# Gate sums transposed by DMA, a third up bank, two key-factor buffers and a start by 128-row pieces

**Trace summary.** The page is one execution under the profiler, slowest core; times in us unless marked ns, Lnnn a source line. Parts: engine busy times, 40 slices in busy tenths (PEclk is TensorE's granted clock), DMA queues, the critical chain, the costliest instruction groups (busy, mean ns, idle before and its releaser), DMA issues.

```text
span 1323.0 us, 17544 instructions; the slowest of 8 cores (1312.7 to 1323.0 us)
## 1 busy us (share of the span) xinstructions
PE 1205.9 (91%) x5952; PEld 557.6 (42%) x5952; DVE 1014.4 (77%) x1223; ACT 670.3 (51%) x728; POOL 172.1 (13%) x250
## 2 busy tenths in 40 slices
PE   4979999965898998899999999999999999898975
PEld 2434444422343443344444444444444444343432
DVE  2753688868778896989788797978879797777742
ACT  0003699978554454454353545435354545656652
POOL 2001344423000000000000000000000002333321
PEclk9998999988899999999999999999999999999988
DMA  9993523264711104058010315801031580211002
GB/s 140 165 180 61 119 90 112 97 146 123 134 41 44 48 25 112 17 123 171 17 56 17 89 41 122 172 17 56 17 89 41 118 176 17 80 49 56 32 32 96
DMA packets 34887, 110.36 MB, mean 83 GB/s; under 512 B 3824, under 2 KB 3952, under 8 KB 29296
## 3 DMA queue, kind: packets, MB, share of 16 engines
q0 software_dynamic: 9360, 57.84, 23.1%
q1 hardware_dynamic: 25440, 51.40, 12.7%
HBM read 141.90 MB, written 16.78 MB: 120 GB/s over the span
## 4 chain that ended last, share of the span: by engine, by line
PE 76%; DVE 7%; issue 6%; ACT 6%; DMA 3%; another core or an unknown queue 0%; DVEq 0%; ACTq 0%; POOL 0%; SPq 0%; POOLq 0%
PE ps L462 15%; PE ps L475 15%; PE ps L494 14%; PE ps L498 14%; PE ps L381 8%; PE ps L400 3%; PE ps L407 3%; DMA xy_h<-arena 2%; PE ptr L509 2%; DVE arena L966 1%; DVE arena L961 1%; DMA arena<-u_pre 1%; DVE arena L953 1%; ACT arena L667 1%; PE ps L446 1%
## 5 line engine op out<-in xcount | busy, mean ns | idle before, releaser
L667 ACT ACTIVATE arena<-arena 128x4096 bf16<-128x4096 bf16 x64 | 231.2, 3612 | 194.3 <-DVE arena L961 194.3
L475 PE MATMUL ps<-arena 128*128 128x512 bf16 x1024 | 239.4, 391 | 31.4 <-ACT arena L671 31.4
L494 PE MATMUL ps<-arena 128*128 128x512 bf16 x1024 | 243.2, 380 | 3.1 <-ACT arena L671 3.1
L462 PE MATMUL ps<-arena 128*128 128x512 bf16 x1024 | 233.9, 387 | 12.8 <-ACT arena L663 12.8
L498 PE MATMUL ps<-arena 128*128 128x512 bf16 x1024 | 241.9, 379 | 0.0
L988 DVE TENSOR_TENSOR arena<-arena,ps 128x512 f32<-128x512 f32 x128 | 87.6, 685 | 118.1 <-PE ps L498 117.8
L475 PEld LDWEIGHTS ps<-arena 128*128 128x128 bf16 x1024 | 100.8, 100 | 156.1 <-issue 48.8
L936 DVE TENSOR_TENSOR arena<-arena 128x1024 bf16<-128x1024 uint16 x256 | 159.4, 686 | 0.0
L462 PEld LDWEIGHTS ps<-arena 128*128 128x128 bf16 x1024 | 100.8, 99 | 136.6 <-issue 24.2
L498 PEld LDWEIGHTS ps<-arena 128*128 128x128 bf16 x1024 | 100.2, 98 | 120.8
L494 PEld LDWEIGHTS ps<-arena 128*128 128x128 bf16 x1024 | 99.7, 98 | 120.1 <-issue 4.9
(11 more groups left out here) (95 smaller groups left out, 911.6 us busy)
## 6 DMA issues: line engine op xcount, KB each, us to landing
arena<-x1t_h SPq DMA_DIRECT2D x16, 1024.0 KB, 5.8
arena<-xy_h SPq DMA_DIRECT2D x64, 256.0 KB, 2.6
arena<-det POOLq DMA_DIRECT2D x8, 1024.0 KB, 13.0
arena<-u_tok SPq DMA_DIRECT2D x16, 512.0 KB, 3.7
arena<-wupt POOLq DMA_DIRECT2D x8, 1024.0 KB, 14.7
arena<-wdnt POOLq DMA_DIRECT2D x8, 1024.0 KB, 9.9
arena<-uem POOLq DMA_DIRECT2D x8, 1024.0 KB, 14.9
out<-arena POOLq DMA_DIRECT2D x16, 512.0 KB, 3.0
```

Source lines behind the costliest of these rows:

```text
L462: m = t.matmul(ps[h][:], x1T[n % 2][:, tt * D + kc * 128: tt * D + (kc + 1) * 128], half(wg, h)[:, kc * 512:(kc + 1) * 512], start=(kc == ...
L475: m = t.matmul(ps[2 + i % 2][:], half(wu, i // 4)[:, kc * 512 + (i % 4) * 128: kc * 512 + (i % 4 + 1) * 128], rhs[:, kc], start=(kc == 0), ...
L494: t.matmul(bank[:], hs[:, ic * CH + tt * 128: ic * CH + (tt + 1) * 128], half(wd, h)[:, ic * 512:(ic + 1) * 512], start=(ic == 0), stop=False)
L667: sc.activation(mw[q % 2], mw[q % 2], AF.Silu, scale=1.0 / XS).then_inc(s_silu, 1)
```

**Starting point.**

| what | value |
|---|---|
| median of 3 runs | 1323.26 us (1319.52 to 1364.73) |
| the profiled execution's own time | 1324.55 us |
| its span, slowest core (core 5) | 1323.0 us |
| TensorE busy | 1205.9 us (91%) |
| VectorE busy | 1014.4 us (77%) |
| ScalarE busy | 670.3 us (51%) |
| TensorE in the chain that ended last | 76% |
| ScalarE copies of the 64 transposed sums from `ptr` | 65.5 us (1024 ns each) |

**Reference program.**

```python
bu = einsum('bld,nd->lbn', u, Bmat)                 # states: x = a*x + bu, a = -softplus(A_diag)
y = einsum('lbn,on->blo', xs, Cmat) + einsum('bld,od->blo', u, Dmat)
x1 = layernorm(u + nan_to_num(layernorm(gelu(y))*ln_gamma + ln_beta))
sim = einsum('pbthn,hkpn->pbthk', q, keys)          # q = x1 @ W_q.T
...
scores, pk = top_k(all_scores, 8)
w = silu(einsum('btd,bthkd->bthk', x1, de) * softmax(scores))
experts_states = einsum('bthk,bthkd->btd', w, ue)
dense = einsum('bti,di->btd', silu(einsum('btd,id->bti', x1, W_up)), W_down)
out = layernorm(x1 + dense + experts_states)
```

**Patch.** The transposes of `stok` leave TensorE and ScalarE: SyncE issues a DMA that transposes each [128, 1024] tile into `sT`. The PSUM bank that held them is now the third of the up products' banks, in turn. The key factors get a second buffer. The first chunk of states is computed by contraction pieces of 128 rows: Bmat and the chunk's input are loaded in eight pairs of pieces, and each pair is multiplied into all eight PSUM banks; the later `u_pre` chunks use eight banks too. The last six output stores are issued by SyncE instead of GpSimd. The order of the cycles' matmuls is otherwise kept.

```diff
+    def transpose_gates(sp, q):
+        sp.wait_ge(s_stok, q + 1)
+        if q >= 6:
+            sp.wait_ge(s_outp, out_after(q - 6))
...
+        sp.dma_start_transpose(sT[q % 6].rearrange("p (k c) -> p k c", k=KC), stok[q % 2]).then_inc(s_sT[q % 6], 16)
...
             for t in range(4):
-                q = 4 * n + t + 3
-                if q < 4 * NCY:
-                    sp.wait_ge(s_arg, q - 2)
-                    load_xy(sp, q)
+                q = 4 * n + t
+                if q > 0:
+                    transpose_gates(sp, q - 1)
+                if q + 3 < 4 * NCY:
+                    sp.wait_ge(s_arg, q + 1)
+                    load_xy(sp, q + 3)
+        transpose_gates(sp, 4 * NCY - 1)
+        for i in range(NT - 6, NT):
+            store_out(sp, i, s_out_sp)
...
-    xyo = at(201, 1024, U16)
+    xyo = [at(201, 1024, U16), at(205, 1024, U16)]
...
+    up_bank = lambda idx: ps[(2, 3, 7)[idx % 3]]
...
-        load_bmt(g, 0)
-        load_uT(g, 0)
-        for j in range(1, 4):
-            load_bmt(g, j)
+        for kc in range(KC):
+            load_piece(g, kc)
...
+    def load_piece(g, kc):
+        g.dma_start(bmt_s[:, kc * D:(kc + 1) * D], bmt[kc]).then_inc(s_bmt[kc], 16)
+        g.dma_start(uT[0][:, kc * CH:(kc + 1) * CH], u_pre[0][:, kc * CH:(kc + 1) * CH]).then_inc(s_u0[kc], 16)
...
+    def pe_bu_first(t):
+        for kc in range(KC):
+            t.wait_ge(s_bmt[kc], 16)
+            t.wait_ge(s_u0[kc], 16)
+            for n in range(KC):
+                m = t.matmul(ps[n][:], bmt_blk(kc, n), uT[0][:, kc * CH:(kc + 1) * CH],
+                             start=(kc == 0), stop=(kc == KC - 1))
+                if kc == KC - 1:
+                    m.then_inc(s_bu, 1)
...
-    def pe_str(t, q):
-        t.wait_ge(s_stok, q + 1)
-        if q == 0:
-            t.wait_ge(s_trev, NT)
-        else:
-            t.wait_ge(s_sT, q)
-        for ec in range(KC):
-            m = t.transpose(ptr[:, ec * 128:(ec + 1) * 128], stok[q % 2][:, ec * 128:(ec + 1) * 128], id_b[:])
-        m.then_inc(s_str, 1)
...
-    def act_sT(sc, q):
-        sc.wait_ge(s_str, q + 1)
...
-        sc.activation(sT[q % 6], ptr[:], AF.Copy).then_inc(s_sT, 1)
```

More of the change, by code:

```diff
@@ L46, in build_nc @@
     brow = dt("brow", [1, D], F32, "ExternalInput")
-    bmt = dt("bmt", [4, 128, KC * 256], F32, "ExternalInput")
+    bmt = dt("bmt", [KC, 128, D], F32, "ExternalInput")
     cmt = dt("cmt", [128, KC * D], F32, "ExternalInput")
@@ L64, in build_nc @@
     sem = lambda n: ctx.enter_context(nc.semaphore(n))
-    arena = sb("arena", [128, 205 * 512], BF16)
+    arena = sb("arena", [128, 207 * 512], BF16)
     def at(kb, cols, d_):
@@ L99, in build_nc @@
     rden = at(200.875, 4, F32)
-    xyo = at(201, 1024, U16)
+    xyo = [at(201, 1024, U16), at(205, 1024, U16)]
     junk = at(203, D, BF16)
-    xyo_x, xyo_y, xyo_t = xyo[:, 0:512], xyo[:, 512:768].bitcast(BF16), xyo[:, 768:1024]
     bn2 = [at(200 + i / 16, 12, F32) for i in range(2)]
@@ L122, in build_nc @@
     st2 = [sb("st2%d" % i, [128, 16], F32) for i in range(4)]
-    ps = [ctx.enter_context(nc.psum_tensor("ps%d" % i, [128, 512], F32)) for i in range(7)]
-    ptr = ctx.enter_context(nc.psum_tensor("ptr", [128, 1024], BF16))
-    pre_bank = [ps[0], ps[1], ps[2], ps[3]]
+    ps = [ctx.enter_context(nc.psum_tensor("ps%d" % i, [128, 512], F32)) for i in range(8)]
+    ptr = ps[7][:].bitcast(BF16)
+    up_bank = lambda idx: ps[(2, 3, 7)[idx % 3]]
     s_vec, s_gb, s_id, s_wq, s_keys = sem("s_vec"), sem("s_gb"), sem("s_id"), sem("s_wq"), sem("s_keys")
-    s_bmt = [sem("s_bmt%d" % i) for i in range(4)]
+    s_bmt = [sem("s_bmt%d" % i) for i in range(KC)]
+    s_u0 = [sem("s_u0%d" % i) for i in range(KC)]
     s_cmt, s_dmt = sem("s_cmt"), sem("s_dmt")
@@ L139, in build_nc @@
     s_x1st = [sem("s_x1st0"), sem("s_x1st1")]
-    s_xyst = sem("s_xyst")
+    s_xyst = [sem("s_xyst0"), sem("s_xyst1")]
     s_wg = [sem("s_wg0"), sem("s_wg1")]
@@ L149, in build_nc @@
                                             sem("s_outp"), sem("s_acc"))
-    s_mask, s_arg, s_silu, s_pair, s_stok, s_str, s_sT = (sem("s_mask"), sem("s_arg"), sem("s_silu"), sem("s_pair"),
-                                                          sem("s_stok"), sem("s_str"), sem("s_sT"))
-    s_ln2, s_fin, s_out = sem("s_ln2"), sem("s_fin"), sem("s_out")
+    s_mask, s_arg, s_silu, s_pair, s_stok = (sem("s_mask"), sem("s_arg"), sem("s_silu"), sem("s_pair"),
+                                                  sem("s_stok"))
+    s_sT = [sem("s_sT%d" % i) for i in range(6)]
+    s_ln2, s_fin, s_out, s_out_sp = sem("s_ln2"), sem("s_fin"), sem("s_out"), sem("s_out_sp")
     s_mhalf, s_first, s_second, s_ls, s_root2, s_ls2, s_small2 = (
@@ L227, in sync_all @@
             for t in range(4):
-                q = 4 * n + t + 3
-                if q < 4 * NCY:
-                    sp.wait_ge(s_arg, q - 2)
-                    load_xy(sp, q)
+                q = 4 * n + t
[7 more added lines that the diff above has]
+            store_out(sp, i, s_out_sp)
+        sp.wait_ge(s_out_sp, 16 * 6)
     def store_x1t(sp, i):
@@ L235, in store_x1t @@
         sp.dma_start(x1t_h[i], stage[i % 2]).then_inc(s_x1st[i % 2], 16)
+    def transpose_gates(sp, q):
+        sp.wait_ge(s_stok, q + 1)
+        if q >= 6:
+            sp.wait_ge(s_outp, out_after(q - 6))
+        elif q == 0:
+            sp.wait_ge(s_x1st[0], 16 * 8)
+            sp.wait_ge(s_x1st[1], 16 * 8)
+            sp.wait_ge(s_sims, NT)
+        sp.dma_start_transpose(sT[q % 6].rearrange("p (k c) -> p k c", k=KC), stok[q % 2]).then_inc(s_sT[q % 6], 16)
     def store_xy(sp, i):
@@ L239, in store_xy @@
         sp.wait_ge(s_x2, i + 1)
-        sp.dma_start(xy_h[i], xyo).then_inc(s_xyst, 16)
+        sp.dma_start(xy_h[i], xyo[i % 2]).then_inc(s_xyst[i % 2], 16)
     def load_x1T(sp, n):
@@ L248, in load_xy @@
         if q < NT:
-            sp.wait_ge(s_xyst, 16 * (q + 1))
+            sp.wait_ge(s_xyst[q % 2], 16 * (q // 2 + 1))
         sp.dma_start(xy[q % 3], xy_h[(q // 4 % NCH) * 4 + q % 4]).then_inc(s_xy[q % 3], 16)
@@ L254, in load_uT @@
         g.dma_start(uT[i], u[i % NCH]).then_inc(s_uT[i], 16)
-    def load_bmt(g, j):
-        g.dma_start(bmt_s[:, j * KC * 256:(j + 1) * KC * 256], bmt[j]).then_inc(s_bmt[j], 16)
+    def load_piece(g, kc):
+        g.dma_start(bmt_s[:, kc * D:(kc + 1) * D], bmt[kc]).then_inc(s_bmt[kc], 16)
+        g.dma_start(uT[0][:, kc * CH:(kc + 1) * CH], u_pre[0][:, kc * CH:(kc + 1) * CH]).then_inc(s_u0[kc], 16)
     def load_half(g, dst, src, r, h, sems):
@@ L319, in pool_all, with store_out @@
                 g.tensor_tensor(s[:, 6:7], s[:, 14:15], mhalf[:], ALU.pow).then_inc(s_root2, 1)
[L320 to L328, removed]
+            if 2 <= i < NT - 4:
+                store_out(g, i - 2, s_out)
+        g.wait_ge(s_out, 16 * (NT - 6))
+    def store_out(eng, i, done):
+        eng.wait_ge(s_fin, i + 1)
+        eng.dma_start(out_h[i * 128:(i + 1) * 128, :], acc[i]).then_inc(done, 16)
     def pool_first(g, i):
@@ L372, in pool_small2 @@
         g.tensor_scalar(s[:, 7:8], s[:, 10:11], s[:, 6:7], -1.0, ALU.mult, ALU.mult).then_inc(s_small2, 1)
+    bmt_blk = lambda kc, n: bmt_s[:, kc * D + n * 128: kc * D + (n + 1) * 128]
+    def pe_bu_first(t):
[7 more added lines that the diff above has]
+                    m.then_inc(s_bu, 1)
     def pe_bu(t, g, n, bank):
@@ L377, in pe_bu @@
             t.wait_ge(s_uT[g], 16)
-        if g == 0 and n % 2 == 0:
-            t.wait_ge(s_bmt[n // 2], 16)
         for kc in range(KC):
-            m = t.matmul(bank[:], bmt_s[:, (n // 2) * KC * 256 + kc * 256 + (n % 2) * 128:][:, 0:128],
-                         uT[g][:, kc * CH:(kc + 1) * CH], start=(kc == 0), stop=(kc == KC - 1))
+            m = t.matmul(bank[:], bmt_blk(kc, n), uT[g][:, kc * CH:(kc + 1) * CH], start=(kc == 0), stop=(kc == KC - 1))
         m.then_inc(s_bu, 1)
@@ L468, in pe_up @@
             t.wait_ge(s_wu[i // 4], 16 * (n // NCH + 1))
-        if n > 0 or i >= 2:
-            t.wait_ge(s_h, n * 8 + i - 1)
+        idx = n * 8 + i
+        if idx >= 3:
+            t.wait_ge(s_h, idx - 2)
+        elif idx < 2:
+            t.wait_ge(s_gelu, 2 * (NT - 1) + i + 1)
         else:
-            t.wait_ge(s_gelu, 2 * (NT - 1) + i + 1)
+            t.wait_ge(s_trev, NT)
         rhs = x1T[n % 2].rearrange("p (t k c) -> p k t c", t=4, k=KC)
         for kc in range(KC):
-            m = t.matmul(ps[2 + i % 2][:], half(wu, i // 4)[:, kc * 512 + (i % 4) * 128: kc * 512 + (i % 4 + 1) * 128], rhs[:, kc],
+            m = t.matmul(up_bank(idx)[:], half(wu, i // 4)[:, kc * 512 + (i % 4) * 128: kc * 512 + (i % 4 + 1) * 128], rhs[:, kc],
                          start=(kc == 0), stop=(kc == KC - 1))
@@ L495, in pe_out @@
                      half(wd, h)[:, ic * 512:(ic + 1) * 512], start=(ic == 0), stop=False)
-        t.wait_ge(s_sT, 4 * n + tt + 1)
+        t.wait_ge(s_sT[(4 * n + tt) % 6], 16 * ((4 * n + tt) // 6 + 1))
         for ec in range(KC):
```

(71 more changed lines are left out.)

**Effect.** Run time went down by 4.4%.

The changed kernel took 1261.38 us (median of 4 runs, 1260.17 to 1268.07), against 1321.72 us for the kernel before: a ratio of 0.956, 95% interval 0.951 to 0.960. So the gain is about 60 us where 42 were forecast, and the time lies at the lower end of the stated range. In some executions a few cores had a lower granted clock (0.83 to 0.96 in place of 0.97) and took longer, so where kernels are compared further down, the median span of the cores above 0.963 is used.

A forecast was written before the change was run, and what follows sets the result against it. TensorE was taken as the bound in the expert cycles; 21 + 8 + 5 + 8 = 42 us of gain gave 1281 us, range 1260 to 1308.

The forecast's parts named there:

- The steady cycle falls from 57.88 us to 55.3: Expert cycles bound by TensorE: losing four gate transposes and the short up-bank wait saves 2.6 us each, 21 us in eight.
- The 32 transposes outside the steady cycles: Transposes in cycles where VectorE and ScalarE set part of the pace: 8 us, less than half the steady price.
- A third up bank: TensorE waits 31.4 us for up banks; eight matmuls, 1.73 us, run ahead at each wait outside steady cycles: 5 us.
- The second key-factor buffer: Two key-factor stores in the chain, 12.73 and 13.41 us, mostly leave ScalarE; VectorE and ScalarE follow closely: 8 of 26 us.
- The piecewise start: First chunk: shortens the first wait of 17.3 us but gives 0, since the stream of loads sets that stage.
- The last stores: Output stores at the end of the kernel: counted as 0 us.
- A transpose might take as long as the stores: Slower case: four 13.4 us DMA transposes in SyncE's queue lengthen 14 cycles some 4 us, about 1380 us; chance 0.07.
- the forecast slack of more than 20 us: Steady cycle: more than 20 us between VectorE's sum and the transposed sums' use, so a DMA transpose should land in time.

**Why the prediction was right, and too small.**

The kernel became faster, by 60 us (1321.7 to 1261.4) where 42 were forecast. The main cause is the one forecast: the transposes of the gate sums left TensorE, which sets the pace of the expert cycles, and their PSUM bank became a third bank for the up products. With these two undone together the kernel's cores took 1304.0 us in place of 1256.0, so they are 48 of 59 us. Of these 48, the third bank is 16 (1271.9 us with the transposes by DMA and two banks) and the transposes 32.

What of the transposes cost the time was shown by a kernel that did them by DMA and, uselessly, on TensorE too, without ScalarE's copies: it lost 27.8 of the 32 us. TensorE's part is the cost; ScalarE's 61 us of copies, off the bound, were worth about 4, less what the DMA transposes may cost themselves.

Point by point, with what was forecast for each:

- *The steady cycle falls from 57.88 us to 55.3, 21 us in eight cycles.* Right in its mechanism: it fell to 55.67, and nine cycles won 19.5 us. That the total is so close is partly luck, since there was one cycle more and 0.4 us less in each: the up products now run ahead, and the down products behind them wait some 0.3 us for a bank, because ScalarE first does the SiLUs of the last up products. With DMA transposes and two banks the cycle is 56.55 us, so 1.3 of the 2.2 us are the transposes and 0.9 the third bank.
- *The 32 transposes outside the steady cycles give 8 us, since VectorE and ScalarE set part of the pace there.* This term was mis-sized, and it is the largest miss: the transposes outside the steady cycles were worth some 20 us, 14 from cycle 1 to cycle 4 and 6 from cycle 13 on (with old transposes and two banks against DMA transposes and two banks). The discount was the error; 32 transposes at the steady price of 0.65 us would have been 21. Where VectorE sets part of the pace, a transpose costs more than its own 0.45 us, because TensorE's in-order queue stands until VectorE has the sum: 12.2 us in five waits between 380 and 600 us in the kernel before, 10.7 us where the useless transposes were added, none where only the DMA transposes. From cycle 1 to cycle 4 the useless transposes cost 13 us. Net of the waits for banks that TensorE has without them, 5 of these are idle time; 5.4 are the transposes' own time, and the rest fits a lower granted clock behind the waits (0.50 for 3 us behind a wait of 3.02 us). A DMA takes the place of an instruction and of its wait: TensorE does other products meanwhile, and waits only where the transposed tile is used.
- *A third up bank gives 5 us beside its share of the steady cycles, 5.4 us at 0.68 each.* Mis-sized too: 16 us in place of 10. The waits of the kernel before were read as they stood there; once the transposes were gone TensorE came to the banks earlier, and with two banks it waited 37.2 us instead of the 31.4 before. With three it waits 17.4 us, and 4.5 us of what is won come back as waits for a bank of the down products (17.9 us in place of 13.4), which leaves 15.3. The price of a wait has to be taken in the kernel that the other parts of the change leave behind.
- *The second key-factor buffer gives 8 of the 26 us that two stores held the chain.* Right: one buffer alone put back costs 7.8 us; ScalarE then waits 7.56 us for a store at 285 us, and the y products end 10 us later.
- *The piecewise start gives nothing, because the stream of loads sets that stage.* Right for the sum: with the old start put back the cores took 1253.6 us, 2.4 less than the changed kernel, and the y products end at the same time (281.7 and 282.2 us) although TensorE's first wait is 5.6 us longer. The reason given is not fully borne out: the changed kernel no longer waits for the fifth chunk's inputs, and with the old start it waits 1.1 us for them, not the 4.8 of the kernel before. The lead is lost earlier: TensorE starts at 8.85 us in place of 16.72, but the second chunk begins at 33.48 us in place of 33.81, behind a wait of 4.69 us for VectorE's scans in the traced core and of 4.5 us for the chunk's inputs in others. At the first y products the old start is even 2.6 us ahead (91.03 and 93.61 us in the traced cores); what makes up for that stays open.
- *The last stores give nothing.* Wrong: 5.4 us. The forecast stopped at TensorE's end. Behind ScalarE's last norm the program ran 10.7 us on with the last stores from GpSimd and 4.4 with them from SyncE. The last store landed 4.2 and 2.7 us behind the norm; the rest is the drain that closes GpSimd's program, 6.3 us in both kernels, which starts behind the last landing when GpSimd issued the store, and beside the store when SyncE did.
- *A transpose might take as long as the stores, 13.4 us, and so lengthen the cycle.* That would have been the slower outcome. The 64 transposes landed in 3.1 us in the median. But 13 of them in the traced core took more than 5 us, up to 30.8, all begun while GpSimd's queue loaded weights. Most of these were covered by the time between the sum and its use. In the first cycle, where the use follows the sum at once, TensorE waited 4.9 us for one that took 3.1 us. Ahead of cycle 3 it waited 0.16 us for one of 13.88 us, and up to 3.1 us at the same place in other cores. The one of 30.8 us kept VectorE waiting 7.6 us for a sum buffer. In the steady cycles from cycle 5 on transposes of up to 18.4 us held nobody up in the traced core, as the forecast slack of more than 20 us has it. So the danger was real while weights were being loaded, and it cost a few microseconds.

The lines that carry the last point, in the changed kernel: first all of the transposes (min/median/max from issue to landing), then from the chain of waits, then from TensorE's timeline, then from VectorE's waits (us in total, times, longest).

```profile
DMA to landing us min/median/max: 3.0/3.1/30.8
```

```profile
489.39 13.88 DMA arena<-arena
```

```profile
387.92 3.37 PE L529 MATMUL ps<-arena 128*128 128x512 bf16 x8 [4.91 <-DMA arena<-arena]
...
503.40 1.89 PE L529 MATMUL ps<-arena 128*128 128x512 bf16 x8 [0.16 <-DMA arena<-arena]
```

```profile
DVE arena L930 <- DMA arena<-arena: 7.6, 1, 7.6
```

The Trainium skill, in "VectorE: DVE Perf Modes", section "The three transpose paths", gives 390 ns for a 128x128 transpose on TensorE and 1309 ns by DMA, and its section "Rules for kernel authors" advises TensorE where PSUM will do as the destination. By that figure, an estimate, the eight blocks of a tile would take 10.5 us by DMA one after the other; they landed in 3.1 us here in the median. TensorE's eight stood in the chain of the kernel before with 0.45 us:

```profile
675.27 0.45 PE ptr L509 x8
```

The measurement decides: the slower path won, because it is off the engine that sets the pace and its landing is covered.

A part of the gain was given back where weights are loaded. In the traced core the cycle from cycle 4 to cycle 5 takes 59.0 us, in place of 55.7 in the other seven: VectorE waits 7.6 us for a slow transpose at 602 us, and TensorE 3.2 us for a weight load at 611 us, which it did not before. The loads of that kind take 17.2 us to land in the median where they took 14.9, and that one took 33.1. The slow transposes and the slow loads fall together; which of them slows the other was not separated. From cycle 3 to cycle 4 the changed kernel takes 67.7 us and the kernel before 66.9, and why stays open.

**What to carry to other kernels.**

Where one in-order engine is the bound, price an instruction on it by its duration, by the wait that it brings into the queue and by the clock behind that wait; moving it to a slower path that nobody waits for can win all three. Read the wait for a buffer anew after every other part of a change: as the engine gets faster, the same two banks cost more. And look behind the bound's last instruction: see which engine's closing drain ends the program, and give that engine's last work to one that closes at once.

**What the runs showed of the hardware that was not expected.**

- A DMA transpose of a 128x1024 bf16 tile landed in 3.1 us in the median of 64, but in 5 to 30.8 us for 13 of them, all begun while weights were being loaded. With the output stores on GpSimd's queue the packets of the hardware queue are 93,024 in place of 25,440, which is 1,056 for each transpose, and its share of the 16 DMA engines is 21.2% in place of 12.7%.
- The drain that closes GpSimd's program took 5.37 us in the kernel before, 5.42 with the old start and 6.27 to 6.32 in the other kernels, the same on all eight cores of each, and the program ended 0.23 us behind it. What sets its length was not separated. SyncE's took 7 ns in the changed kernel. So 10.7 us passed from ScalarE's last norm to the end when GpSimd issued the last stores, and 4.4 us when SyncE did.
- With one key-factor buffer ScalarE stood 7.56 us for a single store of 256 KB, which took 13.66 us in the chain with weight loads in flight, and the y products ended 10 us later.
- Behind a wait of 3.02 us TensorE's granted clock was 0.50 for 3 us, so that 48 matmuls took 12.12 us in place of 10.52: part of the price of a wait is paid behind it.
